# A two-layer transformer on one core: where the look-up of the large weights and the division by the softmax sums are done in the first attention

## The diff under test

Three things change in the first attention. GpSimd looks up the second half of each piece, one table value at a time: it multiplies the comparison by the value in one instruction into a tile `term_p` of its own and adds it to the weights in a second, in bursts ahead of its split of each unit. VectorE keeps the first half, now 16 look-ups in each group.
The reciprocals are no longer transposed. ScalarE copies the weighed values out unscaled; TensorE projects each head apart, two heads at a time (a pair) into the two halves of one bank, and VectorE adds each head's 256 columns to `acc`, scaled by that head's reciprocal, a number for each row there.
The steps O become two for each unit, a slot apart, and the order of the look-ups in the slots changes.

```diff
--- before.py
+++ after.py
@@ -79,7 +78,8 @@
 
-LOOK_UPS = "001111111111111111111111222220"
+LOOK_UPS = "00" + 7 * "110" + "0101000"
+POOL_LOOK_UPS = (0, 0, 2, 2, 3, 1, 4, 4)
 O_AFTER = 2
...
@@ -97,13 +97,12 @@
     for u in range(TT):
-        entries = [*range(u), u + 1, u]
-        for n, j in enumerate(entries):
-            q = SCORE_NO[(u, HG - heads_at_once(u))] + 2 + n // 2
+        for j in range(u + 1):
+            q = SCORE_NO[(u, HG - heads_at_once(u))] + 2 + j // 2
             turned[q].append(("T", u, j))
-            if j <= u:
-                weighed[q + 1].append(("V", u, j))
-        last[min(q + 1 + O_AFTER, SLOTS - 1)].append(("O", u))
+            weighed[q + 1].append(("V", u, j))
+        for pair in range(HG // 2):
+            last[min(q + 1 + O_AFTER + pair, SLOTS - 1)].append(("O", u, pair))
     slots = []
...
@@ -558,33 +553,48 @@
                 if g > 0:
-                    pool.wait_ge(yp, TT * g)
+                    pool.wait_ge(yp, YS * g)
                 pool.tensor_copy(wo_h[:], wo_st[:]).then_inc(s_wosplit, 1)
                 pool.wait_ge(s_wosplit, 2 * g + 1)
                 pool.tensor_tensor(wo_l[:], wo_st[:], f32(wo_h[:]), ALU.subtract).then_inc(s_wosplit, 1)
 
             def unit_split(g, u):
                 n = g * TT + u
-                pool.wait_ge(onorm, n + 1)
+                pool.wait_ge(ocopy, n + 1)
                 if u >= 2:
-                    pool.wait_ge(yp, n - 1)
+                    pool.wait_ge(yp, (n - 1) * (HG // 2))
                 pool.tensor_copy(oh[:, u % 2, :], on[:]).then_inc(osplit, 1)
                 pool.wait_ge(osplit, 2 * n + 1)
                 pool.tensor_tensor(ol[:, u % 2, :], on[:], f32(oh[:, u % 2, :]), ALU.subtract).then_inc(osplit, 1)
 
+            def look_up(g, j):
+
+                cols = slice(PIECE // 2, PIECE)
+                piece = w0[:, g * PIECE + PIECE // 2:(g + 1) * PIECE]
+                if j == 0:
+                    pool.wait_ge(s_lut, 16)
+                    pool.wait_ge(s_idxb, g + 1)
+                pool.tensor_scalar(term_p[:, j % 2, :], idxb[:, cols], float(j), lut_sb[:, j:j + 1],
+                                   ALU.is_equal, ALU.mult).then_inc(s_piece_p, 1)
+                pool.wait_ge(s_piece_p, g * (2 * LUT) + 2 * j + 2)
+                pool.tensor_tensor(piece, term_p[:, j % 2, :], piece, ALU.add).then_inc(s_piece_p, 1)
+
             def group(g, last):
                 split_wo(g)
                 for u in range(TT):
+                    for j in range(sum(POOL_LOOK_UPS[:u]), sum(POOL_LOOK_UPS[:u + 1])):
+                        look_up(g, j)
                     if u == 5 and not last:
                         split_qkv(g + 1)
                     unit_split(g, u)
 
+            pool.memset(term_p[:], 0.0).then_inc(s_piece_p, 1)
             split_qkv(0)
             for g in range(G):
                 group(g, g == G - 1)
 
 
-            pool.wait_ge(ya, G * TT)
+            pool.wait_ge(ya, G * YS)
             pool.dma_start(xg[:], wg1).then_inc(s_xw, 16)
...
@@ -694,21 +705,17 @@
                     elif st[0] == "T":
-                        key = st[1:]
-                        m = ENTRY_NO[key]
-                        act.wait_ge(tr, g * ENTRIES + m + 1)
-                        src = ps[:, T_BANK + m % 2, :]
-                        if is_block(key):
-                            b = BLOCK_NO[key]
-
-                            if b >= PT_RING:
-                                act.wait_ge(pvb, g * BLOCKS + b - PT_RING + 1)
-                            act.activation(pth[:, b % PT_RING, :], src, ACT.Copy).then_inc(tr_h, 1)
-                        else:
-                            u = key[0]
-                            if u >= 1:
-                                act.wait_ge(onorm, g * TT + u)
-                            act.activation(rbc[:], src, ACT.Copy).then_inc(tr_r, 1)
+                        b = BLOCK_NO[st[1:]]
+                        act.wait_ge(tr, g * BLOCKS + b + 1)
+                        if b >= PT_RING:
+                            act.wait_ge(pvb, g * BLOCKS + b - PT_RING + 1)
+                        act.activation(pth[:, b % PT_RING, :], ps[:, T_BANK + b % 2, :], ACT.Copy).then_inc(tr_h, 1)
+                    elif st[0] == "V" and st[1] == st[2]:
+                        u = st[1]
+                        act.wait_ge(pvb, g * BLOCKS + BLOCK_NO[(u, u)] + 1)
+                        if u > 0:
+                            act.wait_ge(osplit, g * (2 * TT) + 2 * u)
+                        act.activation(on[:], ps[:, O_BANK, :], ACT.Copy).then_inc(ocopy, 1)
 
...
@@ -871,26 +879,25 @@
 
-            def look_up(g, n):
-
-                j, half = n // 2, n % 2
-                piece = w0[:, bass.ds(g * PIECE + half * (PIECE // 2), PIECE // 2)]
-
-                def compare(n):
-                    cols = slice(n % 2 * (PIECE // 2), (n % 2 + 1) * (PIECE // 2))
-                    dve.tensor_scalar(hit[:, n % 2, :], idxb[:, cols], float(n // 2), None,
+            def look_up(g, j):
+
+                piece = w0[:, bass.ds(g * PIECE, PIECE // 2)]
+
+                def compare(j):
+                    dve.tensor_scalar(hit[:, j % 2, :], idxb[:, 0:PIECE // 2], float(j), None,
                                       ALU.is_equal).then_inc(s_piece, 1)
 
-                if n == 0:
+                if j == 0:
                     dve.wait_ge(s_idx, (g + 1) * 16)
+                    dve.wait_ge(s_piece_p, g * (2 * LUT) + 1)
                     dve.tensor_copy(idxb[:], idx_st[:]).then_inc(s_idxb, 1)
                     dve.wait_ge(s_idxb, g + 1)
                     compare(0)
-                dve.wait_ge(s_piece, g * (4 * LUT) + 2 * n + 1)
-                dve.scalar_tensor_tensor(out=piece, in0=hit[:, half, :], scalar=lut_sb[:, j:j + 1], in1=piece,
+                dve.wait_ge(s_piece, g * (2 * LUT) + 2 * j + 1)
+                dve.scalar_tensor_tensor(out=piece, in0=hit[:, j % 2, :], scalar=lut_sb[:, j:j + 1], in1=piece,
                                          op0=ALU.mult, op1=ALU.add).then_inc(s_piece, 1)
-                if n + 1 < 2 * LUT:
-                    compare(n + 1)
+                if j + 1 < LUT:
+                    compare(j + 1)
 
...
@@ -930,29 +937,26 @@
                     elif st[0] == "T":
-                        key = st[1:]
-                        m = ENTRY_NO[key]
-                        if key == FIRST_ENTRY[key[0]]:
-                            u = key[0]
+                        _, u, j = st
+                        b = BLOCK_NO[(u, j)]
+                        if j == 0:
                             dve.wait_ge(ex, g * len(SCORES) + softmax_end(u))
-                            dve.reciprocal(rsum[:, u % 2, :], ssum[:, u % 2, :]).then_inc(rc, 1)
-                        if is_block(key):
-                            b = BLOCK_NO[key]
-                            dve.wait_ge(tr_h, g * BLOCKS + b + 1)
-                            dve.tensor_tensor(ptl[:, b % PT_RING, :], ps[:, T_BANK + m % 2, :],
-                                              f32(pth[:, b % PT_RING, :]), ALU.subtract).then_inc(tr_l, 1)
-                    elif st[0] == "V" and st[1] == st[2]:
-                        u = st[1]
-                        n = g * TT + u
-                        dve.wait_ge(tr_r, n + 1)
-                        dve.wait_ge(pvb, g * BLOCKS + BLOCK_NO[(u, u)] + 1)
-                        if u > 0:
-                            dve.wait_ge(osplit, g * (2 * TT) + 2 * u)
-                        dve.tensor_tensor(on[:], ps[:, O_BANK, :], rbc[:], ALU.mult).then_inc(onorm, 1)
+                            dve.reciprocal(rsum[:, u % 4, :], ssum[:, u % 2, :]).then_inc(rc, 1)
+                        dve.wait_ge(tr_h, g * BLOCKS + b + 1)
+                        dve.tensor_tensor(ptl[:, b % PT_RING, :], ps[:, T_BANK + b % 2, :],
+                                          f32(pth[:, b % PT_RING, :]), ALU.subtract).then_inc(tr_l, 1)
                     elif st[0] == "O":
-                        u = st[1]
-                        dve.wait_ge(yp, g * TT + u + 1)
-                        dve.tensor_tensor(acc[:, u, :], ps[:, Y_BANK, 0:D], acc[:, u, :], ALU.add).then_inc(ya, 1)
+                        _, u, pair = st
+                        dve.wait_ge(rc, g * TT + u + 1)
+                        dve.wait_ge(yp, g * YS + u * (HG // 2) + pair + 1)
+                        for k in range(2):
+                            h = 2 * pair + k
+                            if k > 0:
+                                dve.wait_ge(yb, g * YS + u * (HG // 2) + pair + 1)
+                            ins = dve.scalar_tensor_tensor(out=acc[:, u, :], in0=ps[:, Y_BANK, k * D:(k + 1) * D],
+                                                           scalar=rsum[:, u % 4, h:h + 1], in1=acc[:, u, :],
+                                                           op0=ALU.mult, op1=ALU.add)
+                            ins.then_inc(ya if k else yb, 1)
 
...
```

(79 more changed lines are left out.)

## What the kernel has to compute

```python
# layer 0, attention (causal), q, k, v from xn; each key/value head serves four query heads
scores = scale * einsum('bhqd,bhkd->bhqk', q, k)          # masked where key > query
p = exp(scores - max)                                     # unscaled probabilities
out = einsum('bhqk,bhkd->bhqd', p, v) / p.sum(-1)
attn = out.transpose(0, 2, 1, 3).reshape(b, t, H * HD) @ wo
# layer 0, feed-forward
w = lut[idx]                                              # for gate, up and down
ffn = linear(silu(linear(xn, gate)) * linear(xn, up), down)
x = x + attn + ffn
```

## The kernel as it stood

| | before |
|---|---|
| median of 3 executions | 848.88 us |
| lowest to highest | 840.79 to 852.43 us |
| the profiled execution, its time | 843.75 us |
| the profiled execution, its span | 841.9 us |
| busy share of the span: TensorE matmul, VectorE, ScalarE, GpSimd | 88%, 72%, 48%, 18% |
| mean granted TensorE clock, of full speed | 0.976 |
| chain that ended last: TensorE, VectorE, ScalarE | 62%, 20%, 8% |

### Its profile

The page is one execution under the profiler, slowest core; times in us unless marked ns, Lnnn a source line. Parts: engine busy times, 40 slices in busy tenths (PEclk is TensorE's granted clock), DMA queues, the critical chain, the costliest instruction groups (busy, mean ns, idle before and its releaser), DMA issues.

```text
span 841.9 us, 12834 instructions
## 1 busy us (share of the span) xinstructions
PE 739.3 (88%) x4560; PEld 535.9 (64%) x4564; DVE 608.7 (72%) x1103; ACT 400.6 (48%) x820; POOL 154.8 (18%) x114
## 2 busy tenths in 40 slices
PE   0979989979999989899899986996997889999997
PEld 0768767858777868678778765885763444343334
DVE  6439898758898678988588987566457777686703
ACT  0335454345454354453355553262544336756684
POOL 6003231122411222311231212415310000000000
PEclk9979999989999989999999999999999999999999
DMA  5000010010010010000000000700693000000001
GB/s 181 23 28 1 1 39 1 1 54 0 1 37 0 14 41 0 0 0 0 1 1 1 1 0 6 197 1 1 140 237 74 1 1 2 2 1 2 2 2 51
DMA packets 10725, 24.12 MB, mean 29 GB/s; under 512 B 1784, under 2 KB 3832, under 8 KB 10544
## 3 DMA queue, kind: packets, MB, share of 16 engines
q1 hardware_dynamic: 10208, 21.09, 9.2%
q0 software_dynamic: 464, 2.38, 1.5%
HBM read 21.56 MB, written 4.19 MB: 31 GB/s over the span
## 4 chain that ended last, share of the span: by engine, by line
PE 62%; DVE 20%; ACT 8%; issue 8%; DMA 1%; SPq 1%; DVEq 0%; ACTq 0%
PE ps L1183 54%; PE ps L1297 6%; DVE low L1060 4%; DVE ptl L942 3%; DVE nmin L929 3%; ACT pt L813 2%; ACT prob L692 2%; DVE w L890 2%; ACT pth L706 2%; DVE hit L881 2%; DVE xn L856 1%; DVE w0l L917 1%; DVE on L951 1%; ACT xact L791 1%; PE ps L1198 1%
## 5 line engine op out<-in xcount | busy, mean ns | idle before, releaser
L692 ACT ACTIVATE prob<-ps,nmin 128x128 f32<-128x128 f32 (+7 forms) x128 | 94.1, 741 | 90.0 <-DVE nmin L929 88.9
L942 DVE TENSOR_TENSOR ptl<-ps,pth 128x512 fp32r<-128x512 f32 x144 | 98.2, 682 | 38.6 <-ACT pth L706 37.4
L890 DVE SCALAR_TENSOR_TENSOR w<-hit,lut_sb,w 128x576 bf16 (+1 forms) x128 | 115.8, 904 | 1.2 <-DVE hit L881 0.5
L706 ACT ACTIVATE pth<-ps 128x512 fp32r<-128x512 f32 x144 | 84.8, 596 | 66.3 <-PE ps L1297 66.3
L1060 DVE TENSOR_REDUCE low<-ps 128x1 f32<-128x512 f32 (+3 forms) x192 | 94.7, 551 | 24.8 <-PE ps L1183 24.4
L813 ACT ACTIVATE pt<-ps 128x512 f32<-128x512 f32 (+3 forms) x192 | 85.6, 495 | 54.3 <-PE ps L1183 53.1
L929 DVE TENSOR_REDUCE nmin<-ps 128x1 f32<-128x640 f32 (+6 forms) x88 | 89.9, 1024 | 23.5 <-PE ps L1183 18.1
L571 POOL CAST oh<-on 128x512 fp32r<-128x512 f32 x32 | 36.9, 1152 | 371.7 <-DVE on L951 371.7
L1297 PE MATMUL ps<-ident,prob 128*128 128x128 f32 x576 | 90.0, 283 | 16.7 <-DVE ptl L942 13.7
L1297 PEld LDWEIGHTS ps<-ident,prob 128*128 128x128 f32 x576 | 66.7, 144 | 35.2 <-DVE ptl L942 22.8
L1183 PE MATMUL ps<-pth,vh 128*128 128x512 f32 x144 | 69.8, 485 | 7.2 <-DVE ptl L942 7.1
(11 more groups left out here) (220 smaller groups left out, 1619.1 us busy)
## 6 DMA issues: line engine op xcount, KB each, us to landing
wq_st<-wqkv SPq DMA_DIRECT2D x4, 768.0 KB, 4.4
qs<-scratch SPq DMA_DIRECT2D x24, 128.0 KB, 8.4
ks<-scratch SPq DMA_DIRECT2D x24, 128.0 KB, 9.0
idx_st<-idx SPq DMA_DIRECT2D x4, 576.0 KB, 3.7
wo_st<-wo SPq DMA_DIRECT2D x4, 512.0 KB, 3.2
acc<-x SPq DMA_DIRECT2D x8, 128.0 KB, 2.4
w_st<-w SPq DMA_DIRECT2D x1, 1024.0 KB, 12.2
out<-acc SPq DMA_DIRECT2D x4, 256.0 KB, 2.2
```

What stands on the lines that cost most here:

```text
L692: ins = act.activation(prob[:, i % 2, h, 0:causal_width(i)], unit_scores(i, h0)[:, k, :], ACT.Exp, scale=-1.0, bias=nmin[:, i % 2, h:h + 1 ...
L706: act.activation(pth[:, b % PT_RING, :], src, ACT.Copy).then_inc(tr_h, 1)
L890: dve.scalar_tensor_tensor(out=piece, in0=hit[:, half, :], scalar=lut_sb[:, j:j + 1], in1=piece, op0=ALU.mult, op1=ALU.add).then_inc(s_pie ...
L942: dve.tensor_tensor(ptl[:, b % PT_RING, :], ps[:, T_BANK + m % 2, :], f32(pth[:, b % PT_RING, :]), ALU.subtract).then_inc(tr_l, 1)
```

## Forecast, written ahead of the run

TensorE was taken to set the pace in the first attention. From 848.9 us, 34 us on TensorE and 3 us of shorter waits for VectorE's subtraction were taken off, giving 812 us, range 799 to 830.

## Timing with the edit

Slower: a run takes 2.1% more time than it did.

| | before | after |
|---|---|---|
| median of 4 executions | 847.71 us | 864.50 us |
| lowest to highest | 840.79 to 852.43 us | 859.74 to 865.82 us |
| the profiled execution, its span | 841.9 us | 864.0 us |
| mean granted TensorE clock | 0.976 | 0.953 |

The ratio after to before is 1.0208, with a 95% interval of 1.0148 to 1.0268. The changed kernel is slower by about 17 us, where 37 us less than before were forecast. The interval shows a loss, but leaves open whether it is over 2%.

A forecast was written before the change was run, and what follows sets the result against it.

The forecast's parts named there:

- Removing the transposes is worth 34 us: First attention, TensorE: dropping 128 transposes of the reciprocal sums saves 20 us of work and 14 us of waiting.
- The projection matmuls stay the same in number and size: First attention, TensorE: projecting by pairs leaves the projection matmuls unchanged, so no time was added for them.
- VectorE's relief of 66 us: VectorE, four groups: net 66 us less work, so TensorE's 15.2 us of waits for the subtraction shrink by 3 us.
- would take back a few us only: TensorE's clock: a lower clock under denser work would cost a few us only.
- GpSimd's passes at 1.4 us: GpSimd look-ups: two passes over 576 columns, about 1.4 us each, add 46 us to a group; 72 of 106 us fits.
- The rival in the forecast: GpSimd passes take twice that, filling 118 us per group; splits and projections late, near 860 us; chance of slower 0.05.

## Review

### Why the prediction was wrong

The forecast was 812 us from 849, and the kernel came out at 864.5. **The main cause is the projection by pairs with its four scaled additions for each unit.** With the transposes of the reciprocals and their use only left out, the kernel takes 814.18 us (ratio to before 0.9693). With the pairs and scaled additions in as well, and all look-ups still on VectorE, it takes 874.79 us (1.0359). That step also packs the transposes of the probabilities into fewer slots and has ScalarE instead of VectorE copy the weighed values out; neither was run alone. It costs 6.7% of the time before (1.0359 - 0.9693), some 56 us. How it does so shows over three of the attention's four groups: TensorE is idle 39.6 us in place of 22.3, and the 17.3 us more are about its 16.8 us of waits for the additions; and it is busy 340.04 us in place of 314.26 for the same 1896 matmuls, as its clock is 0.92 in place of 1.00. Moving half of the look-ups to GpSimd takes part of that back, down to 1.0208.

- **Removing the transposes is worth 34 us: somewhat high.** The forecast put 20 us for the work and 14 us for the wait on the critical engine. Alone, the removal gave 30.5 us by the medians (844.68 to 814.18) and 26 us by the ratio. Over three groups TensorE's busy time fell by 16.8 us, which is 22 us for four. Its idle time fell by 6.2 us only, 8 us for four: the waits for the reciprocals went (11.3 us), but longer ones for the exponentials came.
- **"The projection matmuls stay the same in number and size", and so cost nothing: this step failed.** Their number stayed, but not their hand-offs. Four heads used to be summed in PSUM and fetched with one addition of 415 ns. Now a pair fills the one bank of PSUM (512 columns that TensorE writes and VectorE reads) that the projection has, and TensorE can't start the next pair before VectorE has done two additions of 480 ns, which can stand behind a row maximum, a subtraction and a look-up in its order. TensorE waited 26.3 us for additions in the first attention, up to 3.4 us at once where two pairs follow each other. With those waits in the sum the forecast would have been 812 + 26 = 838 us, before any slower clock. Two runs of the changed kernel bear this out: with the same instructions, and only three steps of each group moved so that no two pairs are projected back to back, it took 847.57 us (ratio 1.0032); with one of the two additions of each pair left out, 845.82 us (1.0010).
- **VectorE's relief of 66 us was counted as 3 us on TensorE, by a shorter wait for the subtraction: that wait was right in kind, and another took its place.** The waits for the subtraction at the transposes fell by 9.2 us (15.2 to 6.0). Those for the exponentials rose from 2.9 to 17.5 us in the first attention. Over three groups they went from 2.6 us to 14.3; with the reciprocals' transposes alone left out they are 12.3 us, and with only the look-ups moved, and the transposes still there, 12.9 us. So either part of the change is enough for most of it. Which instruction ahead of the exponentials holds them up was not isolated.
- **The clock "would take back a few us only": too little.** Over three groups the same 1896 matmuls kept TensorE busy 314.26 us at a clock of 1.00 (transposes left out), 322.77 us at 0.99 (pairs kept apart), 331.28 us at 0.94 (the change) and 340.04 us at 0.92 (the change with all look-ups on VectorE). So the change paid 17 us of busy time more than the first of these, in three groups alone. The forecast had the clock fall under denser work; the densest of these, busy 314.26 of 336.6 us, kept 1.00, and the clock fell around gaps. The stretch from 198.6 to 205.4 us ran at 0.50, which is the 1.2 GHz level. It begins inside a wait of 3.42 us, which followed a wait of 2.08 us after less than 1 us of work. With the pairs kept apart, the wait at this place is 2.07 us, no second one follows, and the clock stays at 1.00. The Trainium skill, "TensorE: Matmul & The Clock Gate", section "What's actually happening", says that throttled is the default state and activity lifts it. By that rule idle time is paid twice, and the traces agree in direction: three steps moved within a group took 8.4 us of idle time and 8.5 us of busy time away together. They show no fixed price for it: 39.6 us of idle time went with a clock of 0.92 (all look-ups on VectorE), 39.0 us with 0.97 (one addition of each pair left out). That the gaps and not something else lower the clock was not isolated.
- **GpSimd's passes at 1.4 us: the first was mis-sized.** The compare-and-multiply took 2385 ns on average, the addition 1469 ns. The rival in the forecast (passes of twice the time fill the group, 860 us) came near the right time by luck: GpSimd was busy 255 of 378 us, 85 us in a group of 126, and did not fill it. With its look-ups left out the changed kernel took 843.64 us, so they cost 17 us by the ratios (21 by the medians) there. Against all look-ups on VectorE (874.79 us) that same run is 29 us faster by the ratios: so much was VectorE's relief, with its look-ups in other slots, worth once TensorE waited for its additions, and GpSimd's look-ups took 17 of it back. In the old order, with the reciprocals transposed, the move from VectorE to GpSimd cost 6 us net. Part of the cost is direct: VectorE's 64 comparisons took 32.0 us beside them and 19.4 us without them, its 64 multiply-and-adds 63.8 and 59.1 us.

The loss is not one thing that adds up. Leaving out GpSimd's look-ups, moving three projection steps of each group, or leaving out half of the additions each brought the changed kernel back to within 0.4% of the kernel before (843.64, 847.57 and 845.82 us). The reading that fits all three, which no run isolates, is that each shortens the same loop: additions late, projection late, clock low. None brings the 30 us of the removal. What stays open is how the cost of the pairs divides between the waits at the bank, VectorE's own work (61.5 us of scaled additions for 13.3 us of plain ones and 21.9 us of multiplications) and the packed slots. A kernel with a second bank for the projection was not tried, since all eight are in use here.

### What to carry to other kernels

Price a changed producer and consumer pair by its hand-offs, not its instruction counts: where a single buffer is handed over twice as often, look at what the other engine does in its fixed order between two hand-offs, and count that as a wait on the critical engine. Time one part of a compound change alone: here the removal alone was 3.1% faster, and the compound was 2.1% slower. When instructions are merely moved between slots, keep two uses of one buffer from being neighbours; here that was worth 15 us by the ratios.

### What the hardware showed that wasn't expected

- A comparison of 576 bfloat16 columns on VectorE takes 295 to 309 ns in all 64 cases with GpSimd's look-ups left out, and up to 1547 ns with them. The one at 194.06 us ended 0.16 us behind GpSimd's addition. The Trainium skill, "SBUF — State Buffer", section "SBUF: two separate sides", has the two engines share a port pair, which GpSimd's instruction or one of certain forms of VectorE's holds to its end while the other blocks; the row agrees.
- It seems to go the other way too. GpSimd's cast of 512 columns took 1131 ns (median of 32) in the kernel before, where VectorE did a look-up beside it (258.33 to 259.78 beside the cast from 258.48 to 259.61). It took 613 ns after the change, and 612 ns with only the look-ups moved, though VectorE still wrote `on` there.
- On GpSimd the number of columns says little about the price of a pass: a compare-and-multiply of 576 columns took 2229 ns (median), an addition of two float32 tiles of 576 columns 1431 ns, a cast of 512 columns 613 ns.
